# Five unread products in front of tile 0's second transposes, and five in front of tile 1's seventh key product

## The edit

Five passes of 128x512 with `A_hi` and `A_lo`, which tile 1's key products use too, are put at two places; nothing reads their result. At the first they write bank 4, behind the wait for the bank and in front of the wait for `tz`; at the second they write bank 7, in front of the wait for bank 0.

```diff
+UNREAD_T2, UNREAD_K0_LATE = 5, 5
...
-            def unread_products(b, count):
+            def unread_products(b, count, hi=w10_hi, lo=w10_lo):
                 for _ in range(count):
-                    pe.matmul(BANK[b], w10_hi[:, 0, :], w10_lo[:, 0:SUBS, :], start=True, stop=True,
+                    pe.matmul(BANK[b], hi[:, 0, :], lo[:, 0:SUBS, :], start=True, stop=True,
                               skip_group_check=True)
...
                     if t == 0 and j < 2:
                         pe.wait_ge(prep_v, j + 1)
+                    if (j, t) == (6, 1):
+                        unread_products(7, UNREAD_K0_LATE, A_hi, A_lo)
                     wait_free(pe, b, name, j, t)
                     mm3(BANK[b], A_hi[:, j, :], A_lo[:, j, :], op_hi[:, :], op_lo[:, :]).then_inc(full[b], 1)
...
                     wait_free(pe, b, name, j, t)
                     if (j, t) == (3, 0):
                         unread_products(b, UNREAD_T3)
+                    elif (j, t) == (2, 0):
+                        unread_products(b, UNREAD_T2, A_hi, A_lo)
                     pe.wait_ge(z_ready[t], j)
```

## The computation

```python
x = x + xattn0(layernorm(x), ctx)     # 8 heads of 64, scores over 64 context rows
x = x + ffn0(layernorm(x))            # RMS norm, 16 experts, top 4 by a softmax gate, x + routed sum
x = x + xattn1(layernorm(x), ctx)     # 16 heads of 8
x = x + ffn1(layernorm(x))            # 8 experts, top 2, silu(x @ W1) @ W2

def xattn0(x, ctx):
    q, k, v = x @ Wq, ctx @ Wk, ctx @ Wv
    return softmax(q @ k.T / 8) @ v @ Wo + bo          # per head
def ffn0(x):
    t = x * rsqrt(mean(x * x) + eps) * scale
    route = top4_softmax(t @ gate_w.T + gate_b)
    return x + sum(route[e] * (swiglu(t @ w1[e].T + b1[e]) @ w2[e].T + b2[e]) for e in range(16))
```

## Baseline

| | |
|---|---|
| time, median of 3 runs | 291.08 us (290.94 to 292.4) |
| profiled execution: its time | 291.21 us |
| profiled execution: span of the slowest core (7) | 289.6 us |
| spans of the 8 cores | 288.2 to 289.6 us |
| TensorE busy | 268.9 us (93%) |
| VectorE busy | 205.6 us (71%) |
| ScalarE busy | 171.6 us (59%) |
| GpSimd busy | 78.4 us (27%) |
| chain that ended last: TensorE's share | 74% |

### One profiled run, no edit

The page is one execution under the profiler, slowest core; times in us unless marked ns, Lnnn a source line. Parts: engine busy times, 40 slices in busy tenths (PEclk is TensorE's granted clock), DMA queues, the critical chain, the costliest instruction groups (busy, mean ns, idle before and its releaser), DMA issues.

```text
span 289.6 us, 6333 instructions; the slowest of 8 cores (288.2 to 289.6 us)
## 1 busy us (share of the span) xinstructions
PE 268.9 (93%) x1987; PEld 207.3 (72%) x1987; DVE 205.6 (71%) x578; ACT 171.6 (59%) x424; POOL 78.4 (27%) x72
## 2 busy tenths in 40 slices
PE   7998796999999868799999699999999999999994
PEld 3742473445888656476887587787999899999994
DVE  0526686588688978999988786897565786555553
ACT  2566949799766664887758743668433433333430
POOL 2134036785556553531465220000000100000000
PEclk9999999799999999999999999999999999999999
DMA  6999300000000000000000000000000000000000
GB/s 153 295 320 346 118 2 0 0 2 2 1 2 0 2 2 0 1 2 2 2 1 1 2 0 3 0 2 1 2 2 0 3 32 5 2 3 0 1 2 36
DMA packets 2080, 9.81 MB, mean 34 GB/s; under 512 B 240, under 2 KB 384, under 8 KB 1536
## 3 DMA queue, kind: packets, MB, share of 16 engines
q1 hardware_dynamic: 2048, 9.41, 10.3%
HBM read 8.88 MB, written 0.52 MB: 32 GB/s over the span
## 4 chain that ended last, share of the span: by engine, by line
PE 74%; DVE 10%; ACT 5%; issue 5%; DMA 2%; POOL 1%; DVEq 0%; SPq 0%; ACTq 0%; POOLq 0%
PE ps L682 20%; PE ps L448 9%; PE ps L595 8%; PE ps L449 8%; PE ps L450 8%; PE ps L500 5%; PE ps L545 3%; PE ps L645 3%; PE ps L527 2%; DMA ctx_t<-ctxT 2%; DVE x L1004 2%; PE ps L634 2%; ACT kp L720 2%; PE ps L535 1%; PE ps L625 1%
## 5 line engine op out<-in xcount | busy, mean ns | idle before, releaser
L796 ACT ACTIVATE work<-ps 128x512 f32<-128x512 f32 x64 | 38.3, 601 | 61.2 <-PE ps L450 60.4
L682 PEld LDWEIGHTS ps<-w_sb,work 128*128 128x128 f32 x512 | 65.6, 191 | 7.5 <-issue 2.9
L682 PE MATMUL ps<-w_sb,work 128*128 128x128 f32 x512 | 67.1, 275 | 0.3 <-DVE x_in L1023 0.3
L1012 DVE SCALAR_TENSOR_TENSOR work<-work,ps 128x512 f32<-128x512 f32 x64 | 42.7, 681 | 21.3 <-ACT work L796 21.1
L1079 POOL TENSOR_TENSOR work<-work 128x512 f32<-128x512 f32 x32 | 40.9, 1278 | 37.1 <-ACT work L784 37.1
L1004 DVE SCALAR_TENSOR_TENSOR x<-ps,r,x 128x128 f32<-128x128 f32 x128 | 35.9, 343 | 5.5 <-PE ps L595 4.7
L595 PEld LDWEIGHTS ps<-w,work 128*128 128x128 f32 x256 | 32.0, 191 | 8.8 <-issue 7.6
L595 PE MATMUL ps<-w,work 128*128 128x128 f32 x256 | 35.3, 281 | 2.3 <-POOL work L1079 2.2
L781 ACT ACTIVATE work<-work 128x512 f32<-128x512 f32 x32 | 20.2, 632 | 23.4 <-DVE work L991 23.4
L1052 POOL TENSOR_TENSOR rs<-vv,minus_half 128x4 f32<-128x4 f32 (+1 forms) x8 | 9.7, 1216 | 87.6 <-DVE vv L867 87.0
L991 DVE TENSOR_SCALAR work<-ps,packed 128x512 f32<-128x512 f32 x32 | 23.8, 744 | 3.5 <-PE ps L450 3.4
(11 more groups left out here) (142 smaller groups left out, 461.0 us busy)
## 6 DMA issues: line engine op xcount, KB each, us to landing
work<-w SPq DMA_DIRECT2D x1, 2048.0 KB, 17.3
w_sb<-w SPq DMA_DIRECT2D x1, 2048.0 KB, 24.7
work<-w10T SPq DMA_DIRECT2D x1, 1024.0 KB, 10.6
w<-w20T SPq DMA_DIRECT2D x1, 1024.0 KB, 19.2
ex<-qk SPq DMA_DIRECT2D x1, 512.0 KB, 5.0
ctx_t<-ctxT SPq DMA_DIRECT2D x2, 256.0 KB, 8.4
x_in<-x SPq DMA_DIRECT2D x2, 256.0 KB, 9.0
pt<-vo SPq DMA_DIRECT2D x1, 512.0 KB, 7.9
```

The lines of the kernel that those rows point to most:

```text
L682: mm = pe.matmul(BANK[yb][:, P * s:P * s + P], s1[:, j % 4, P * s:P * s + P], w21_sb[:, j, :], start=(c == 0 and s == 0), stop=(c == C1 - ...
L796: act.activation(th1[:, j % 2, :], BANK[b], ACT.Tanh, scale=0.5).then_inc(th1_ready[t], 1)
L1012: dve.scalar_tensor_tensor(out=s1[:, j % 4, :], in0=th1[:, j % 2, :], scalar=1.0, in1=BANK[hb], op0=ALU.add, op1=ALU.mult).then_inc(free[h ...
```

## Expected

No single engine was taken as the bound where the change acts; TensorE waits for others there and is the chain from the seventh key product on. The terms -1.4 + 0.8 + 0.1 = -0.5 us gave 290.6 us, between 289.8 and 291.8.

## Timing with the edit

The edit saved 0.68% of the run time.

| | before | after |
|---|---|---|
| time, median of 20 executions | 292.14 us | 289.98 us |
| ratio after to before, 95% interval | | 0.9932 (0.9913 to 0.9951) |
| profiled execution: time, span of the slowest core | 291.21, 289.6 us | 290.28, 288.7 us |
| spans of the 8 cores | 288.2 to 289.6 us | 287.1 to 288.7 us |

The change makes the kernel 0.68% faster. The 292.14 us of before is from the same comparison; the 291.08 us that the prediction set out from was the median of three.

A forecast was written before the change was run, and what follows sets the result against it.

The forecast's parts named there:

- the low clock would go: TensorE around tile 1's seventh key product: the ten added passes should end the low clock, for 1.4 us.
- The price, 1.4 us: Whole span: full-clock core 4 ends at 288.2 us, 1.4 us earlier, bounding what the slowest core can win.
- the first five passes would delay the seventh key product's free bank by 0.75 us: Ahead of tile 0's second transposes: passes take about 1.3 us, partly hidden by ScalarE; read and free bank 0.75 us later.
- the second five passes would cost at most 0.1 us: Ahead of tile 1's seventh key product: the passes fit 1.40 us of idling and cost at most 0.1 us.
- -0.5 us forecast: Whole kernel: -1.4 + 0.8 + 0.1 = -0.5 us, with all cores about alike afterwards.
- the added cost, put at 0.85 us: Up to the seventh key product: 0.75 us of delay from the first five passes and 0.1 us from the others.
- a gain at the key product mostly reaches the end: From the seventh key product on, TensorE is the chain, so a delay or gain at 51 us mostly reaches the end.
- The chance of 0.13: Whole kernel: chance of faster by over 0.5%; within 0.5% had 0.75, slower by over 0.5% 0.12.
- The rival: Around the change: clock falls anyway or a little later, delays of 0.75 and 0.1 us add: 292.0 us; no own chance.

## Looking back

### Why the time came out lower than forecast

The main cause is shown: a stretch at half clock is gone. Before, seven of the eight profiled cores ran TensorE at 1.2 GHz (granted clock 0.5) for some microseconds between 49 and 56 us, behind 1.21 us of idling ahead of tile 0's second transposes (the first place), the gate's eight small products and 1.40 us of idling ahead of tile 1's seventh key product (the second place); afterwards all eight run at 2.4 GHz. Over the executions, 284 of 336 core spans of the kernel before, in two later comparisons, had a mean clock under 0.997, and none of 144 after the change. From the start of tile 0's second normalisation to the end the seven cores with the low clock took 244.4 to 244.9 us, and the eight cores afterwards 243.5 to 243.7: 1.1 us less in the median. With the passes at the second place alone, where every step up to the seventh key product's second pass comes when it came before, the clock stayed full and sixteen profiled cores took 243.0 to 243.4 us. The Trainium skill, page "TensorE: Matmul & The Clock Gate", section "What's actually happening", names these two levels; the trace agrees, with passes that step by 0.43 us at the low and 0.23 us at the high one.

Point by point:

- That the low clock would go was right. The price, 1.4 us, was read as the difference of two whole spans, the slowest core against the one core at full clock. Counted from the start of the normalisation, that core gained 244.63 - 243.39 = 1.24 us on the slowest; the remaining 0.16 us came from an earlier start, so the reading was faulty. That its size was near is luck: against the sixteen cores with the second five alone (median 243.2 us) the low clock cost 1.4 us.
- That the first five passes would delay the seventh key product's free bank by 0.75 us was wrong, and it is the step that failed. The transposes did start 0.97 us later and ScalarE's read of them 0.74 us, as forecast, but VectorE read the gate's result, which frees the bank, at the same 5.9 us behind the start of the normalisation. With the first five passes alone it did so at 5.92 us, and the key product's second pass came at 6.58 us, against 6.56 before. VectorE's subtraction on that path was already held up by GpSimd's subtraction of weights (1.81 us before, 1.07 after, the same end), so the delay lay in a wait that was there anyway. The forecast followed the order of the steps and didn't ask why that one subtraction took so long.
- That the second five passes would cost at most 0.1 us was too little for the two together: the gate itself is 0.74 us later, the passes run past the moment when the bank is free, and the key product's second pass comes 6.90 instead of 6.55 us behind the start of the normalisation, 0.35 us. With the second five alone it was 6.55, so there they cost nothing. At the end of the span 0.13 us of it is left against the one core that had full clock before (243.52 and 243.39 us), 0.3 us against the sixteen cores with the second five alone.
- The sum within one core is therefore -1.24 + 0.13, or by the sixteen cores -1.4 + 0.3, which is -1.1 us both ways, against -0.5 us forecast: the added cost, put at 0.85 us, was 0.1 to 0.3 us. That a gain at the key product mostly reaches the end was right: the first expert product came 1.21 us earlier (9.26 against 10.47 us).
- The rest up to the 2.2 us between the medians of 20 (292.14 and 289.98 us) lies in what the profile of a single execution doesn't hold. In a third of the executions of the kernel before in the two later comparisons (14 of 42) the slowest core had a mean clock under 0.99, a longer loss than the profiled 0.994; other long ones had 0.991 to 0.994. The forecast's base of 291.08 us was a median of three, and these 20 executions of before lie 0.7 us above the two later comparisons (291.4 us) as well. How much of the 2.2 us each of these makes stays open, since the cores of those 20 executions weren't recorded.
- The chance of 0.13 for more than 0.5% faster was too low for a change that takes the loss from nearly all cores in all executions: the time of the slowest of eight gains also when the worst cases go.
- The rival, that the clock would fall all the same, didn't come true: no core fell near the change.

Two other explanations were tried and fell. A shorter VectorE subtraction isn't the gain: with the second five passes alone it took 1.81 us as before, and the kernel took no more than with both (289.88 and 289.58 against 289.98 us); with the transposes delayed by a wait instead of by passes it took 0.78 or 0.79 us on the three slowest cores, and the kernel took 294.16 us, 1.0% more than before. Nor are both places needed: with the passes at the first place alone the kernel took 289.91 and 289.82 us, at the second alone 289.88 and 289.58 us, in two comparisons each with before at 291.4 us (of the four ratios one, 0.9968, has an interval that reaches 1.0005).

Open: with one half alone, 10 of 40 executions took more than 291 us, seven of them with a slowest core of 289.5 to 290.9 us at full clock; with both, none of 18 did. No profile caught one, and the changed kernel wasn't timed beside the halves. In the profiles each half alone is the shorter: 243.0 to 243.4 us behind the start of the normalisation on all 32 cores, against 243.5 to 243.7 with both. So whether both together are worth more than one half is not settled.

### What to carry to other kernels

Where the granted clock falls behind a few short stretches of idling, try work at any one of them before filling all: here five unread passes, about 1.2 us, in either place kept the clock, and both together made one product 0.35 us late. The work needn't fill the stretch that it stands at: the first five passes left 0.97 us of it and shortened the later one. Price a delay by the wait that ends last behind it, and look for an instruction on that path that is longer than its kind: it may be held up already and swallow the delay. For a time that is the slowest of eight cores, count over several executions how many cores carry the loss, since one profile shows only one draw.

### What the runs showed of the hardware that was not expected

In the kernel before no stretch of TensorE's idling around the change was longer than 1.40 us, and yet the clock fell on seven of eight cores behind two of them; the eighth, with the same idling (1.23 and 1.39 us), kept it. Neither place had to be free of idling to keep the clock. With the five passes at the first place alone TensorE idled 0.97 us ahead of them and 0.66 us ahead of the seventh key product; at the second alone the 1.22 us ahead of the transposes stayed and at most 0.16 us of the later stretch. In both all eight profiled cores kept the full clock. One longer stretch was followed by the fall: when the transposes came behind 2.43 to 2.46 us of idling, the clock had fallen on all cores of the profiled execution by 48 us, and on three it stayed at half until 57 or 58 us.

The same VectorE subtraction of 128x512 took 0.70 to 1.81 us, by when the GpSimd instruction beside it ended. On 62 of 64 profiled cores that was the 2.37 us subtraction of weights, and VectorE ended 0.5 to 0.6 us behind it however early it had started. On the two others, both with the transposes delayed by a wait, VectorE started as late as that subtraction ended or later; it then ran beside GpSimd's next instruction, an addition, took 1.78 and 1.56 us, and again ended about 0.54 us behind it.
